# Attention matmuls gathered at the end of each slot by key block, ctx loaded after x1's wait, all slots unrolled

**Trace summary.** How to read it: one execution, slowest core, us unless ns; L and a number is a source line. 1 busy time by engine, 2 the same in 40 slices (tenths; PEclk the granted TensorE clock), 3 DMA queues, 4 the chain that set the end, 5 groups by cost and what they waited for, 6 DMA issues and landing times.

```text
span 312.2 us, 5428 instructions
## 1 busy us (share of the span) xinstructions
PE 305.8 (98%) x1835; PEld 242.1 (78%) x1835; DVE 233.4 (75%) x452; ACT 172.4 (55%) x405; POOL 124.0 (40%) x70
## 2 busy tenths in 40 slices
PE   8999999999999999999999999999999999999996
PEld 3778778778878788787888878888887888887685
DVE  6565876596787978778787877878788787866783
ACT  4734565554647645474664547465455755546560
POOL 2762330609054180824519072360906337060320
PEclk9999999999999999999999999999999999999999
DMA  7703235272534426363352634436253443227123
GB/s 265 274 20 115 87 103 153 68 232 90 187 110 131 150 72 196 117 173 122 112 177 70 186 110 142 154 93 210 68 185 112 126 150 105 80 84 184 38 69 134
DMA packets 32304, 40.99 MB, mean 131 GB/s; under 512 B 6702, under 2 KB 15406, under 8 KB 32284
## 3 DMA queue, kind: packets, MB, share of 16 engines
q1 hardware_dynamic: 32140, 40.73, 41.8%
q10 hardware_dynamic: 144, 0.01, 0.0%
HBM read 28.22 MB, written 12.51 MB: 130 GB/s over the span
## 4 chain that ended last, share of the span: by engine, by line
PE 87%; DVE 5%; DMA 3%; ACT 2%; SPq 1%; issue 1%; DVEq 0%
PE ring_ps L935 36%; PE pv_ps L1118 27%; PE ring_ps L943 5%; PE s_ps L1059 4%; PE s_ps L1070 4%; PE ring_ps L1023 4%; PE pv_ps L935 2%; PE ring_ps L1031 2%; PE s_ps L935 1%; DMA kq_dram<-kq_parts 1%; DVE x L752 1%; DMA kq_st<-kq_dram 1%; DVE shift L688 1%; ACT pt_h L491 1%; PE ring_ps L1102 1%
## 5 line engine op out<-in xcount | busy, mean ns | idle before, releaser
L389 POOL TENSOR_TENSOR out_sb<-scaled,x 128x512 f32<-128x512 f32 x30 | 48.3, 1613 | 156.6 <-DVE scaled L763 156.6
L477 ACT ACTIVATE probs<-s_ps,shift 128x512 f32<-128x512 f32 x60 | 41.1, 688 | 41.2 <-DVE shift L688 41.2
L472 ACT CAST v_h<-ring_ps 128x256 fp32r<-128x256 f32 x60 | 22.3, 372 | 64.9 <-PE ring_ps L935 64.9
L777 DVE TENSOR_TENSOR pt_l<-pt,pt_h 128x512 fp32r<-128x512 f32 x56 | 45.2, 811 | 17.2 <-ACT pt_h L491 17.2
L1118 PE MATMUL pv_ps<-pt_h,v_h 128*128 128x512 f32 x124 | 52.0, 419 | 0.3 <-ACT pt_h L495 0.3
L1118 PE MATMUL pv_ps<-pt_h,v_l 128*128 128x512 f32 x124 | 51.4, 415 | 0.0
L1118 PE MATMUL pv_ps<-pt_l,v_h 128*128 128x512 f32 x124 | 49.4, 399 | 0.4 <-DVE pt_l L777 0.4
L384 POOL TENSOR_TENSOR x_l<-x_sb,x_h 128x1024 fp32r<-128x1024 f32 x16 | 38.5, 2404 | 19.9 <-DVE x_h L629 17.1
L711 DVE TENSOR_TENSOR phig<-ring_ps,pack_a 128x256 f32<-128x256 f32 x60 | 25.3, 422 | 23.2 <-ACT v_h L472 23.2
L688 DVE TENSOR_REDUCE shift<-s_ps 128x1 fp32r<-128x512 f32 x60 | 37.3, 681 | 3.1 <-PE s_ps L1059 3.1
L935 PE MATMUL ring_ps<-pgv_wh,ctx_h 128*128 128x512 f32 x120 | 39.3, 409 | 0.1
(11 more groups left out here) (169 smaller groups left out, 501.7 us busy)
## 6 DMA issues: line engine op xcount, KB each, us to landing
ctx_sb<-ctx_dram SPq DMA_DIRECT2D x16, 512.0 KB, 4.8
x_sb<-x_dram SPq DMA_DIRECT2D x16, 512.0 KB, 3.6
out_dram<-out_sb SPq DMA_DIRECT2D x31, 256.0 KB, 2.1
kq_st<-kq_dram SPq DMA_DIRECT2D x45, 128.0 KB, 2.7
kq_dram<-kq_parts SPq DMA_DIRECT2D x60, 64.0 KB
inv_all<-inv_dram SPq DMA_DIRECT2D x15, 256.0 KB, 4.0
pgv_raw<-w_pgv_dram SPq DMA_DIRECT2D x1, 512.0 KB, 4.6
klast_all<-klast_dram SPq DMA_DIRECT2D x4, 128.0 KB, 3.2
```

Of the source, the lines that this page charges most:

```text
L389: nc.gpsimd.tensor_tensor(out_sb[b.of2()][:, c, :], scaled[:, c, :], x1[b.of4()][:, c, :], ALU.add).then_inc(out_saved, 1)
L472: nc.scalar.copy(v_h[a.of4()][:, j, :], bank(a, f"pgv{j}")[:, PG:]).then_inc(vh_saved, 1)
L477: nc.scalar.activation(probs[:, j, :], s_ps[j][:], ACT.Exp, bias=shift[:, j:j + 1].bitcast(F32), accum_out=rowsum[:, j:j + 1]).then_inc(ex ...
L777: nc.vector.tensor_tensor(pt_l[:, i, :], pt[:, i, :], pt_h[:, i, :].bitcast(F32), ALU.subtract).then_inc(ptl_saved, 1)
```

**Timings so far.**

| | before |
|---|---|
| time, median of 3 | 315.15 us (315.03 to 315.19) |
| profiled execution: its time, its span | 314.37 us, 312.2 us |
| TensorE matmul busy | 305.8 us, 98% |
| VectorE busy | 233.4 us, 75% |
| ScalarE busy | 172.4 us, 55% |
| GpSimd busy | 124.0 us, 40% |
| granted TensorE clock | 1.0 throughout |
| chain that ended last | TensorE 87%, VectorE 5%, DMA 3%, ScalarE 2% |

**Computes.**

```python
# first block, CI = 128 (x, ctx: [C, N]); the batch norm is one scale and one shift per channel
theta, phi, g = theta_w @ x + theta_b, phi_w @ ctx + phi_b, g_w @ ctx + g_b
W  = theta.T @ phi / N_of_phi            # [N, N]; reassociated in the kernel as theta.T @ (phi @ g.T)
x1 = batch_norm(w_w @ (W @ g.T).T + w_b) + x
# second block, D = C // 8 = 32
q, k, v = Wq.T @ x1 + bq, Wk.T @ ctx + bk, Wv.T @ ctx + bv
out = v @ softmax(q.T @ k, axis=keys).T + x1
```

**Change tried.** On TensorE the slots from 3 to 14 take the order of slot 2: pgv2, pgv3, theta, mt, next pgv0, t1, transposed scores, wy0, wy1, next pgv1, k, q, and then all 24 attention matmuls, by key block with both output halves in turn, with the scores after the second key block. Slot 15 gathers its attention likewise. ScalarE takes over the high part of the next x (`x_h`), which VectorE made; VectorE makes the high part of ctx of batch s+2 right after pgv3 instead of at the slot's end, and its saves follow the new order. GpSimd makes ctx's low part at the slot's start, both x and ctx before the outputs' additions. SyncE loads ctx of batch s+3 after the wait for x1 of batch s (before: batch s+2, ahead of that wait), and stacks k and q before it handles the shift of the previous batch. The loop over slots is written out, and VectorE's wait for `out_saved` holds in all slots.

```diff
 # all engines
-            for n in range(6):
+            for n in range(B):
                 slot(Batch(0, n))
-            with eng.Fori(2, B // 4) as quad:
-                for off in range(-2, 2):
-                    slot(Batch(quad, off))
...
 # SyncE
-                elif at_most(s, B - 3) and not is_static(s, 1):
-                    load_ctx(s.plus(2))
                 if at_most(s, B - 3):
                     sp.wait_ge(x1_saved, count(s, CK, CK))
                     load_x(s.plus(2))
+                    if at_least(s, 1) and at_most(s, B - 4):
+                        load_ctx(s.plus(3))
+                if at_least(s, 3) and at_most(s, B - 2):
+                    write_kq(s)
...
+                    stack_kq(s)
...
+                    stack_shift(s.plus(-1))
+                    store(s.plus(-2), 0)
+                    write_inverse(s.plus(-1))
+                    store(s.plus(-2), 1)
+                    spread_inverse(s.plus(-1))
+                    return
...
 # GpSimd
+                if at_least(s, 3) and at_most(s, B - 3):
+                    split_low(s.plus(2))
+                if at_most(s, B - 2):
                     split_x(s.plus(1))
                 if at_least(s, 2):
                     add_out(s.plus(-2), 0)
-                if at_most(s, B - 2) and not is_static(s, 2):
-                    split_x(s.plus(1))
...
                     add_out(s.plus(-2), 1)
-                if at_most(s, B - 3):
+                if at_most(s, 2) and isinstance(s.quad, int):
                     split_low(s.plus(2))
...
 # ScalarE, slots 3 to 14 (the new order; x_h is new on this engine)
+                    save_theta_high(s)
+                    save_mt(s)
+                    split_x_high(s.plus(1))
+                    save_v_high(s.plus(1), 0)
+                    save_t1_high(s)
+                    transposed_exponential(c, 0)
+                    save_pt_high(c, 0)
+                    transposed_exponential(c, 1)
                     save_pt_high(c, 1)
...
                     transposed_exponential(c, 2)
...
+                    save_v_high(s.plus(1), 1)
+                    save_pt_high(c, 2)
+                    save_k_high(s)
+                    save_q_high(s)
...
+                    transposed_exponential(c, 3)
+                    save_pt_high(c, 3)
+                    for j in range(NT):
+                        exponential(b, j)
...
 # VectorE, slots 3 to 14
-                    row_inverse(b)
-                    scale_out(c, 1)
                     if at_most(s, B - 3):
                         split_high(s.plus(2))
+                    save_theta_low(s)
+                    save_pgv(s.plus(1), 0)
+                    save_t1_low(s)
+                    save_x1(s, 0)
+                    save_pt_low(c, 0)
+                    save_x1(s, 1)
+                    save_pt_low(c, 1)
+                    save_pgv(s.plus(1), 1)
+                    save_pt_low(c, 2)
+                    save_k_low(s)
+                    save_q_low(s)
...
+                    save_pt_low(c, 3)
+                    row_max(b, range(NT))
+                    scale_out(c, 0)
+                    scale_out(c, 1)
+                    row_inverse(b)
...
 # TensorE, slots 3 to 14
                     project_pgv(s, 2)
                     project_pgv(s, 3)
...
-                        transposed_scores(c)
-                        project_theta(s)
-                        product_mt(s)
-                        attend(c, 0, range(0, 4))
...
-                        project_pgv(s.plus(1), 0)
...
-                        product_t1(s)
-                        attend(c, 0, range(4, 9))
-                        product_wy(s, 0)
-                        product_wy(s, 1)
-                        scores(b)
-                        attend(c, 0, range(9, 12))
-                        project_pgv(s.plus(1), 1)
-                        project_k(s)
-                        project_q(s)
...
-                        attend(c, 1, range(0, 12))
+                    project_theta(s)
+                    product_mt(s)
+                    project_pgv(s.plus(1), 0)
+                    product_t1(s)
+                    transposed_scores(c)
+                    product_wy(s, 0)
+                    product_wy(s, 1)
+                    project_pgv(s.plus(1), 1)
+                    project_k(s)
+                    project_q(s)
...
+                    for i in range(NT):
+                        for h in range(CK):
+                            attend(c, h, range(3 * i, 3 * i + 3))
+                        if i == 1:
+                            scores(b)
```

More of the change, by code:

```diff
@@ L248, in run_slots @@
         def run_slots(eng, slot, end):
-            for n in range(6):
+            for n in range(B):
                 slot(Batch(0, n))
-            with eng.Fori(2, B // 4) as quad:
-                for off in range(-2, 2):
-                    slot(Batch(quad, off))
-            slot(Batch(0, B - 2))
-            slot(Batch(0, B - 1))
             end()
@@ L339, in slot @@
                     load_x(s.plus(2))
+                    if at_least(s, 1) and at_most(s, B - 4):
+                        load_ctx(s.plus(3))
+                if at_least(s, 3) and at_most(s, B - 2):
+                    write_kq(s)
+                    if is_static(s, LAST - 1):
+                        write_last_k()
+                    stack_kq(s)
+                    if is_static(s, LAST - 1):
+                        spread_last_k()
+                    stack_shift(s.plus(-1))
[4 more added lines that the diff above has]
+                    return
                 if at_least(s, 1) and not is_static(s, LAST):
@@ L345, in slot @@
                     write_kq(s)
-                if is_static(s, LAST - 1):
-                    write_last_k()
                 if at_least(s, 1):
@@ L351, in slot @@
                     stack_kq(s)
-                if is_static(s, LAST - 1):
-                    spread_last_k()
                 if at_least(s, 1):
@@ L405, in slot @@
             def slot(s):
-                if is_static(s, 2):
+                if at_least(s, 3) and at_most(s, B - 3):
+                    split_low(s.plus(2))
+                if at_most(s, B - 2):
                     split_x(s.plus(1))
@@ L409, in slot @@
                     add_out(s.plus(-2), 0)
-                if at_most(s, B - 2) and not is_static(s, 2):
-                    split_x(s.plus(1))
-                if at_least(s, 2):
                     add_out(s.plus(-2), 1)
-                if at_most(s, B - 3):
+                if at_most(s, 2) and isinstance(s.quad, int):
                     split_low(s.plus(2))
@@ L434, in split_high, with split_x_high @@
                 nc.scalar.copy(ctx_h[b.of2()][:], ctx_sb[b.of4()][:]).then_inc(ctx_h_done, 1)
+            def split_x_high(a):
+                act.wait_ge(x_loaded[a.of2()], a.uses2() * 16)
+                act.wait_ge(theta_ready, count(a.plus(-1), 1, 1))
+                nc.scalar.copy(x_h[:], x_sb[a.of2()][:]).then_inc(x_h_done, 1)
             split_high(Batch(0, 0))
@@ L562, in slot @@
                         exponential(b, j)
+                elif is_static(s, LAST):
+                    save_v_high(s, 2)
+                    save_v_high(s, 3)
+                    save_theta_high(s)
[4 more added lines that the diff above has]
+                    save_pt_high(c, 0)
+                    transposed_exponential(c, 2)
+                    save_pt_high(c, 1)
+                    transposed_exponential(c, 3)
[4 more added lines that the diff above has]
+                        exponential(b, j)
                 else:
@@ L610, in end @@
+                    save_pt_high(c, 2)
+                    save_k_high(s)
+                    save_q_high(s)
+                    if is_static(s, LAST - 1):
+                        save_last_k_high()
+                    transposed_exponential(c, 3)
+                    save_pt_high(c, 3)
+                    for j in range(NT):
+                        exponential(b, j)
             def end():
@@ L757, in scale_out @@
                 dve.wait_ge(pv_ready, count(b, CK, c + 1))
-                if isinstance(b.quad, int) and at_least(b, 1):
+                if at_least(b, 1):
                     dve.wait_ge(out_saved, count(b.plus(-1), CK, c + 1))
@@ L839, in slot @@
                     split_high(s.plus(2))
+                elif is_static(s, LAST):
+                    save_pgv(s, 2)
+                    save_pgv(s, 3)
+                    save_theta_low(s)
+                    save_t1_low(s)
+                    save_pt_low(c, 0)
+                    for h in range(CK):
+                        save_x1(s, h)
+                    save_pt_low(c, 1)
+                    row_max(b, range(2))
+                    save_pt_low(c, 2)
+                    row_max(b, range(2, NT))
+                    save_pt_low(c, 3)
[3 more added lines that the diff above has]
+                    scale_out(c, 1)
```

(67 more changed lines are left out.)

**Estimate beforehand.** The prediction took TensorE to bound the kernel, its matmuls busy 98% of the span. Uncovered bank waits less fewer switches gave about 1.2 us over 11 slots, 13 us: 315.15 + 13 = 328 us, range 322 to 334.

**Effect.** Run time went up by 8.5%.

The changed kernel takes 341.60 us (median of 4, 341.33 to 341.89) against 315.17 us before (median of 4): a ratio of 1.0847, 95% interval 1.0831 to 1.0863, so 26.4 us slower where 13 us were forecast. In the profiled executions the spans are 340.0 and 312.2 us, 27.8 us apart.

The account below looks back on a forecast made before the run.

Parts of the forecast that it names:

- TensorE bounds the kernel, and it can only gain where it waited: Whole kernel: matmuls are busy 98% of the span, no matmul is removed, and TensorE hardly waits in slots 4 to 14.
- Theta to next pgv0 costs about 0.9 us per slot: Both use ring bank 0; without the transposed scores between mt and pgv0, TensorE idles about 0.9 us per slot.
- VectorE's ctx cast pushes this further: On VectorE the ctx cast, now ahead of theta's low part, may delay next pgv0 slightly more; no size given.
- ScalarE's x_h delays wy0 by 0.15 us: ScalarE makes x_h, about 1.05 us, ahead of pgv0's and t1's saves, so wy0 waits an estimated 0.15 us.
- pgv1 waits some 0.3 us for x1: Next pgv1 waits for the first x1 save, 0.72 us of VectorE, behind only 0.7 us of wy1: some 0.3 us.
- Fewer switches give back 0.15 us: On TensorE, fewer switches between attention and the small products give back perhaps 0.15 us per slot.
- The sum is about 1.2 us per slot: Waits less the gain from fewer switches: about 1.2 us in each of the 11 slots 4 to 14, 13 us.
- Slot 3 and the tail I take as even, within 1 us: Outside slots 4 to 14, slot 3 and the kernel's end were to take as long as before, within 1 us.
- the shift's DMAs land 2 us before they are needed: The moved DMAs (shift, ctx, inverse) were estimated to land some 2 us before they are needed.
- The unrolling removes nothing visible: Writing out the loop over slots was expected to remove no visible time.

**Why the direction was right and the size half of what came.**

**The cause.** The kernel became 26.4 us slower for two reasons. First, with the attention matmuls taken out from between the projections, TensorE waits in each slot for PSUM banks that ScalarE and VectorE have not yet emptied: the period went from 18.42 to 20.19 us, 19.6 us over eleven slots. Giving theta its own bank took 1.06 us out of every slot (330.0 us in all), giving wy0 one as well another 0.53 (322.9 us). Second, SyncE's new order put the shift of batch 13 (the row that the transposed scores of slot 15 need) behind the DMAs of the last k, so that TensorE stood for 3.5 us in slot 15 and then ran at the lower clock: handling that shift first took 341.6 to 335.3 us. With both cured, and the order of TensorE, ScalarE, VectorE and GpSimd as in the changed kernel, it took 318.2 us, 1.0% above the kernel before.

Where a steady slot's time went is read from the distances between the starts of its steps, one slot of each trace:

| from the start of each step to the next, us | before | changed | both cured |
|---|---|---|---|
| pgv2 and pgv3 | 2.80 | 2.88 | 2.79 |
| theta | 1.41 | 1.47 | 1.41 |
| mt | 0.80 | 1.81 | 0.92 |
| next pgv0 and t1 | 1.71 | 1.71 | 1.71 |
| transposed scores | 0.91 | 1.26 | 1.12 |
| wy0 and wy1 | 1.39 | 1.78 | 1.42 |
| next pgv1 | 1.47 | 1.58 | 1.56 |
| k and q | 1.01 | 1.09 | 1.01 |
| 24 attention matmuls | 5.98 | 5.65 | 5.73 |
| scores | 0.94 | 0.94 | 0.94 |
| the slot | 18.42 | 20.17 | 18.61 |

**"TensorE bounds the kernel, and it can only gain where it waited": right in the main.** The matmuls are the same in number, and none of the eleven slots became shorter. But the attention did gain though TensorE hardly waited in it, as the step on the switches shows.

**"Theta to next pgv0 costs about 0.9 us per slot": right in mechanism, a little small.** In the trace pgv0 starts 1.82 us behind mt where it was 0.80 before, and with theta in its own bank 0.91. With that bank the slot became 1.06 us shorter, for theta itself no longer waits for pgv2's saves either: it starts 0.46 us behind the last pair of pgv3 instead of 0.59. The first pair of matmuls after such a wait spans 0.70 us instead of 0.63. That VectorE's ctx cast pushes this further did not come true in the steady slots: the cast took 0.68 us there and VectorE then waited 0.56 us for theta's high part.

**"ScalarE's x_h delays wy0 by 0.15 us": wrong in mechanism and too small.** ScalarE was idle for 1.17 us between x_h and pgv0's save. wy0 waited because pgv0's bank takes 1.2 us to empty (0.37, 0.42 and 0.41 us on two engines) and only t1 and the transposed scores, 0.25 and 0.93 us, stand in between; it came 0.35 us later behind the transposed scores than before. **"pgv1 waits some 0.3 us for x1": right;** it came 0.39 us later. Giving wy0 its own bank took back only 0.53 of the two together, as wy0 then still waited 0.2 us for t1's low part.

**"Fewer switches give back 0.15 us": right in direction, and more than that.** In the kernel before, the attention stood in four pieces (of 4, 5, 3 and 12 matmuls: four, and not the five of the kernel's description), now in two of 12, and its 24 matmuls take 5.65 us instead of 5.98. That it is the switches is read from the rows and not tested by a run: in the kernel before, the second matmul of a piece started 0.32 to 0.42 us behind the first where these followed mt, t1 or q, and 0.23 us within a piece.

**"The sum is about 1.2 us per slot": this step failed; it was 1.75 us.** The waits that the forecast named came to 1.01 + 0.35 + 0.39 where 0.9 + 0.15 + 0.3 stood. Others it put at nothing: theta for pgv2's saves (0.14) and k for the second half of x1 (0.11), with 0.08 more from k to the attention. Less the 0.33 us that the attention gave back this is 1.75 us, some 6 us more than forecast over eleven slots. Nor are two banks the whole cure: with them the slot is still 0.2 us longer than before, because mt, wy0 and k then wait for pgv3's low part, t1's low part and x1 (0.12, 0.21 and 0.09 us), which outweighs the 0.25 us gained in the attention.

**"Slot 3 and the tail I take as even, within 1 us": this step failed outright.** From theta of slot 15 to the last matmul it took 36.43 us instead of 28.82, of which 0.9 us is the transposed scores' new place behind theta; with the shift ahead of the last k's DMAs it took 30.02. The forecast estimated that the shift's DMAs land 2 us before they are needed, and applied that to all slots. In a steady slot it is rather 0.9 us, an estimate: the second of them was issued 4.4 us into the slot, the scores are wanted at 7.9, and in slot 15 the scores started 2.6 us after that issue. In slot 14 the four reads of the last k stand directly ahead of the shift as well, 2.05 us from the first issue to the shift's (the write of the last k, 0.49 us, fell into a wait of the queue and cost little). So the shift's row was issued 6.3 us after the next slot's start; and slot 15 wants the transposed scores 5.2 us after its start and not 7.9, since no pgv0 and t1 stand ahead of them. They were due at 302.9 and started at 306.6. The granted clock went from 1.00 to 0.50, the 1.2 GHz level, from 306.2 to 313.1, and the work up to the first attention matmul took a further 2.55 us. The Trainium skill, "TensorE: Matmul & The Clock Gate", section on the HAM clock gate, says that the slower clock is the default and that activity releases it, and its section on HAM oscillation describes a wait for a DMA that sends the engine back to it; by that rule, the trace agrees, with 1.00 before the wait and 0.50 behind it. Without the late shift the kernel took 335.3 us, still 7 us above the forecast of 328, so this step alone does not make the miss.

**Slot 3.** It was to be even as well and became about 1.5 us longer. VectorE's cast of ctx met GpSimd's subtraction and took 2.77 instead of 0.68 us, and theta's low part came behind it, so that pgv0 waited 1.50 us and not 0.77 as in a steady slot: here the cast did push the wait further. The Trainium skill, "Advanced Engine Details and Errata", section on VectorE performance modes, says that GpSimd and VectorE's two-port modes share a port and block each other; the trace agrees with these two durations. Moving the cast cured the cast but stretched other work of VectorE in the same way, so how much of the 1.5 us is the collision's is open.

**The loop.** "The unrolling removes nothing visible" was nearly right: the kernel before with only its loop written out (which also gives every slot the waits that some had) took 313.85 us, 0.3% less.

**What to carry to other kernels.**

Before filler matmuls are moved away, list for each reuse of a PSUM bank how long its readers take to empty it, and what remains between the two uses; the difference, with a tenth of a microsecond for the restart (0.31 us from the first matmul to the second instead of 0.23), is an estimate of the loss in every slot. Count every such bank, and the operands that the next product waits for: the small ones, left out here, theta's for pgv2's saves and k's for x1, came to 0.25 us per slot. A free bank can stand in for the filler: two that were idle for more than half of a slot (from 136.6 to 149.3 of 20.2 us) took back 1.6 of 1.77 us here. And price the first and the last slot by themselves: a queue whose order is good in the steady state can be late in the one slot that carries additional DMAs, and the wait is then paid again in clock.

**What the runs showed of the hardware.**

In the changed kernel a single wait of TensorE of 3.5 us (303.15 to 306.62) came with 6.8 us at 1.2 GHz (306.2 to 313.1), although TensorE was busy for most of that time; the steady slots with bank waits of up to 0.8 us each kept 2.4 GHz throughout. With theta and wy0 in banks of their own the wait was 3.0 us (to 288.2), and the clock fell only at 290.4, after TensorE had worked again and had waited another 0.55 us, and was back at 293.8. So the price of one and the same late DMA was 6.3 us in one kernel and 4.8 us in the other. With the shift handled earlier the clock did not fall at all.

VectorE's 128x1024 cast from SBUF to SBUF took 0.68 us alone and 2.77 us when it began 0.16 us behind a GpSimd operation of 2.38 us; its 128x512 subtraction from SBUF to SBUF took 0.68 us alone, and 1.42 and 2.20 us in the same company. Each of the three ended about 0.55 us after the GpSimd operation that it met. Theta's low part, which VectorE reads from PSUM, took 0.75 us beside GpSimd's subtraction (at 120.78, with that running from 120.31 to 122.68) and no more.
